# Expert tiles of an audio tower begun inside the last batch, tile maps with tiles on partitions, down weights loaded in another order

## The edit

After the routing of the fourteenth batch, VectorE finds the expert with the most rows so far. Its first six tiles are full by then, so they need neither map nor fill, and they become tiles 0 to 5. In the last batch, the gate and up products of tiles 0 and 1 stand between that batch's own operations; tiles 2 to 5 follow at once. The map of the other tiles is computed with one tile on each partition, turned by three transposes on TensorE and copied into a row. SyncE issues all nine fills, with loads of tiles 4 and 5 between them. The order in which down matrices are loaded and split changes, with other buffers and waits, and their processing moves to other places of the pipeline's step. Tile buffers are laid out anew, the PSUM banks of the tiles change, and the loops' first rounds are written out. The diff, cut to its core:

```diff
+EARLY = 6
...
+        FREE_Z = c2.at
...
+        FREE_B = c2.at
...
-        draw = lambda n: DRAW[n if n < 4 else 2 + n % 2]
...
+        draw = lambda n: raw_d[(0, 1, 2, 0, 2, 0, 3, 2)[n]]
...
+        EARLY_BUFFERS, LATE_BUFFERS = Carve(FREE_B), Carve(FREE_Z)
+        xin = [EARLY_BUFFERS((D,)) for _ in range(2)]
+        meta = [EARLY_BUFFERS((XW - D,)) for _ in range(6)]
...
+        ga = [LATE_BUFFERS((F,)) for _ in range(2)]
+        gaTh, gaTl = LATE_BUFFERS((FC, 128), f16), LATE_BUFFERS((FC, 128), f16)
+        yo = [LATE_BUFFERS((D,)) for _ in range(2)]
...
+        meta_of = lambda i, k: meta[i] if isinstance(i, int) and i in (4, 5) else meta[k]
...
-        DOWN = [4, 5, 6, 7, 0, 1, 2, 3]
+        DOWN = [4, 5, 2, 3, 6, 7, 0, 1]
...
-            with sp.Fori(0, B - 3) as c:
...
                     sp.wait_ge(s["a_h1"], B)
                 if n == 2:
                     sp.wait_ge(s["b_stacks"], B)
-                    sp.wait_ge(s["b_vz"], B)
-                if n == 3:
+                if n >= 2:
+                    sp.wait_ge(s["d_high"], n - 1)
+                if n in (3, 4, 5, 7):
+                    sp.wait_ge(s["d_split"], {3: 1, 4: 3, 5: 4, 7: 5}[n])
+                if n == 6:
                     sp.wait_ge(s["b_T_ps"], B * STACKS)
-                if n >= 4:
-                    sp.wait_ge(s["d_split"], n - 1)
                 sp.dma_start(draw(n).rearrange("p (c d) -> p c d", c=FC),
                              fWd[DOWN[n]].rearrange("(c p) d -> p c d", p=128)).then_inc(s[f"ld_wd{n % 2}"], 16)
 
+            shift_rows(LAST - 2)
+            keep_h2(LAST - 3)
+            def load_rows(i, row):
+                k = i % 4
+                sp.wait_ge((s["m_xT_ps0"], s["m_xT_ps1"])[k % 2], i // 2 + 1)
+                sp.dma_start(xin[k % 2], x_rows[ds(row, 128), 0:D]).then_inc((s["m_x0"], s["m_x1"])[k % 2], 16)
+
+            def load_meta(i, k, row):
+                if i >= 4:
+                    sp.wait_ge(s["m_y"], i - 2)
+                sp.dma_start(meta[i], x_rows[ds(row, 128), D:XW]).then_inc(s[f"m_meta{k}"], 16)
...
             load_down(0)
             load_down(1)
+            free_h2(LAST - 3)
             shift_rows(LAST - 1)
             keep_h2(LAST - 2)
             load_down(2)
-            free_h2(LAST - 2)
             load_down(3)
             load_down(4)
+            load_down(5)
+            free_h2(LAST - 2)
+            sp.wait_ge(s["m_early"], 1)
+            first = sp.value_load(first_e[0:1, 0:1], min_val=0, max_val=NE - 1)
+            load_rows(0, first * REGION)
+            load_meta(0, 0, first * REGION)
+            load_rows(1, first * REGION + 128)
+            load_meta(1, 1, first * REGION + 128)
+            load_down(6)
             shift_rows(LAST)
             keep_h2(LAST - 1)
-            load_down(5)
-            load_down(6)
             load_down(7)
             free_h2(LAST - 1)
+            load_rows(2, first * REGION + 256)
+            load_meta(2, 2, first * REGION + 256)
             keep_h2(LAST)
-
-
+            load_rows(3, first * REGION + 384)
+            load_meta(3, 3, first * REGION + 384)
+
+            def fill(*experts):
+                for e in experts:
+                    n = sp.value_load(counts[0:1, e:e + 1], min_val=0, max_val=B * S)
+                    sp.dma_start(x_rows[ds(n + e * REGION, 128), :], zer[:]).then_inc(s["m_fill"], 16)
+
+            sp.wait_ge(s["m_zero"], 1)
+            sp.dma_start(x_rows[PADROW:PADROW + 128, :], zer[:]).then_inc(s["m_fill"], 16)
             sp.wait_ge(s["m_counts"], 1)
-            sp.wait_ge(s["m_zero"], 1)
-            for e in range(NE // 2):
-                n = sp.value_load(counts[0:1, e:e + 1], min_val=0, max_val=B * S)
-                sp.dma_start(x_rows[ds(n + e * REGION, 128), :], zer[:]).then_inc(s["m_fill"], 16)
-            sp.dma_start(x_rows[PADROW:PADROW + 128, :], zer[:]).then_inc(s["m_fill"], 16)
+            fill(0, 1, 2, 3, 4, 5)
+            load_rows(4, first * REGION + 512)
+            load_meta(4, 0, first * REGION + 512)
+            fill(6, 7)
+            load_rows(5, first * REGION + 640)
+            load_meta(5, 1, first * REGION + 640)
             sp.wait_ge(s["m_fill"], 16 * (NE + 1))
...
+            sp.wait_ge(s["m_maps"], 2)
+
+            for i in range(EARLY, 8):
+                m_load(i, i % 4, i // 2)
...
+            G, U, XT, AT, Y = 1, 2, 5, (7, 6), 4
...
+            def m_up(i, par, e, which, chunks=range(DC)):
+                if which == 0:
+                    pe.wait_ge(s["m_xT"], i + 1)
+                    pe.wait_ge(s["m_silu"], i)
+                else:
+                    pe.wait_ge(s["m_a"], i)
+
+                for c in chunks:
+                    for n, (xp, wp) in enumerate(((xTh[par], WH), (xTh[par], WL), (xTl[par], WH))):
+                        last = mm(bank((G, U)[which], (F,)), xp[:, c], flat(wp[:, ds(e, 1), c, F * which:F * (which + 1)]),
+                                  start=(c == 0 and n == 0), stop=(c == DC - 1 and n == 2))
+                if DC - 1 in chunks:
+                    last.then_inc((s["m_g_ps"], s["m_u_ps"])[which], 1)
...
+            first = []
+
+            def m_begin(c):
+                if final(c):
+                    pe.wait_ge(s["w_split"], NE * DC)
+                    pe.wait_ge(s["m_early"], 1)
+                    first.append(pe.value_load(first_e[0:1, 0:1], min_val=0, max_val=NE - 1))
+                    m_transpose_x(0, 1, U)
+                    m_up(0, 0, first[0], 0)
+
+            def m_early_up(c, i, which, *chunks):
+                if final(c):
+                    m_up(i, i % 2, first[0], which, chunks)
+
+            def m_early_x(c, i):
+                if final(c):
+                    pe.wait_ge(s["m_xT"], i)
+                    m_transpose_x(i % 2, i // 2 + 1)
+
+            def m_early_a(c, i):
+                if final(c):
+                    m_transpose_a(i, i % 2)
+
             def step(m1, k0, k1, k2, k3):
                 z_weigh_values(m1, 2)
+                m_early_up(m1, 0, 1, 0)
                 z_scores(k0, 1, 0)
                 b_transpose(k1)
                 z_scores(k0, 3)
                 z_transpose_stacks(k0, 2)
                 z_scores(k0, 2)
                 c_context_back(m1, 1)
+                m_early_up(m1, 0, 1, 1)
                 z_scores(k0, 5)
                 b_project(k1, 0)
                 z_scores(k0, 4)
                 b_project(k1, 1)
                 z_scores(k0, 7, 6)
                 c_transpose_context(m1)
+                m_early_x(m1, 1)
                 z_scores(k0, 9)
                 a_transpose(k2)
                 z_scores(k0, 8)
                 c_output(m1, 1)
                 z_scores(k0, 11)
                 c_output(m1, 0)
+                m_early_a(m1, 0)
+                m_early_up(m1, 1, 0, 0)
                 z_scores(k0, 10)
                 a_project_q(k2)
                 a_project_k(k2, 0)
                 z_transpose_max(k0)
+                m_begin(k0)
                 a_project_k(k2, 1)
                 a_project_v(k2)
                 a_scores(k2)
                 z_shift(k0, 0, 1)
                 c_transpose_h2(m1)
+                m_early_up(m1, 1, 0, 1)
                 z_shift(k0, 2, 3)
                 c_logits(m1)
+                m_early_up(m1, 1, 1, 0, 1)
+                m_early_x(m1, 2)
...
+            def m_turn_maps():
+                pe.wait_ge(s["m_maps"], 1)
+                for n in range(3):
+                    last = tr(bank(0, (3 * TILES,))[0:1, TILES * n:TILES * (n + 1)], m_tab[0:TILES, n:n + 1], ident[0:TILES, 0:TILES])
+                last.then_inc(s["m_tab_ps"], 1)
...
                 for k in range(1, 5):
...
-
-            with pe.Fori(0, (TILES - 2) // 4 - 1) as j:
+                    if known is None:
+                        for n in {1: (1, 3), 2: (4,), 3: (5,), 4: ()}[k]:
+                            e[n] = expert(4 * j + n)
+                    elif k == 2:
+                        m_turn_maps()
+
+            m_four_steps(0, known={n: first[0] for n in range(EARLY)})
+            pe.wait_ge(s["m_maps"], 2)
...
+            def m_early_silu(c, i):
+                if final(c):
+                    m_silu(i, i, 0)
+
+            def m_early_a(c, i):
+                if final(c):
+                    m_copy_a(i)
+
+            def m_table(c):
+                if final(c):
+                    A(yo[1][:, 0:2], asc[:], ACT.Silu)
+
             def step(m1, k0, k1, k2, k3):
+                d_first_part(k1, 4)
                 z_copy_stack(k1, 2)
                 b_scale_qkv(k2, 0)
+                d_first_part(k1, 5)
                 c_copy_cx(k0)
-                d_first_part(k0, 7)
-                d_first_part(k1, 3)
+                d_first_part(k1, 6)
                 b_scale_qkv(k2, 1)
                 d_first_part(k2, 0, 1)
                 a_copy_x(k3)
                 a_bias(k3, 0)
                 a_bias(k3, 1)
+                m_early_a(k0, 0)
```

(215 more changed lines are left out.)

247 lines of the change are left out of this document (85 added, 162 removed).

## The computation

```python
logits = flat @ Wr                                   # flat: 4000 x 256, 8 experts
topv, topi = jax.lax.top_k(jax.nn.softmax(logits, axis=-1), K)   # K = 2
topv = topv / jnp.sum(topv, axis=-1, keepdims=True)
w = jnp.sum(jax.nn.one_hot(topi, E) * topv[..., None], axis=1)
g = jnp.einsum('td,edf->etf', flat, Wg)              # 256 -> 512
u = jnp.einsum('td,edf->etf', flat, Wu)
o = jnp.einsum('etf,efd->etd', jax.nn.silu(g) * u, Wd)
out = jnp.clip(residual + jnp.einsum('te,etd->td', w, o), -100.0, 100.0)
```

## The kernel as it stood

| what | value |
|---|---|
| median of 3 runs | 1039.54 us (1039.18 to 1039.93) |
| the profiled execution | 1038.92 us, span 1037.1 us |
| TensorE matmul busy | 910.5 us, 88% of the span |
| VectorE busy | 696.1 us, 67% |
| ScalarE busy | 524.9 us, 51% |
| chain that ended last | PE 76%, DVE 8%, DMA 6%, ACT 4%, issue 3% |
| busy TensorE, 655 to 675 us | 0.69, 0.00, 0.00, 0.66 us in the four stretches of 5 us |
| granted TensorE clock there | 0.59, 0.50, 0.50, 0.50 |

### Its profile

How to read it: one execution, slowest core, us unless ns; L and a number is a source line. 1 busy time by engine, 2 the same in 40 slices (tenths; PEclk the granted TensorE clock), 3 DMA queues, 4 the chain that set the end, 5 groups by cost and what they waited for, 6 DMA issues and landing times.

```text
span 1037.1 us, 22529 instructions
## 1 busy us (share of the span) xinstructions
PE 910.5 (88%) x6394; PEld 594.6 (57%) x6395; DVE 696.1 (67%) x1918; ACT 524.9 (51%) x1150; POOL 329.2 (32%) x519
## 2 busy tenths in 40 slices
PE   7999945899999999999899767199999999999950
PEld 2787834566666666666566433156666666666630
DVE  6789644789999999999898745444444454454425
ACT  3877522566666677677666545133333333333320
POOL 1000001234444444444344423223334334334330
PEclk7999976899999999999999878689999999999985
DMA  6322100001101110011111222323343333333439
GB/s 159 108 82 82 42 1 0 1 12 34 27 26 31 31 31 25 27 28 28 29 31 32 73 82 85 95 45 56 59 62 53 61 60 55 61 62 52 63 56 292
DMA packets 67926, 58.03 MB, mean 56 GB/s; under 512 B 25245, under 2 KB 59583, under 8 KB 67888
## 3 DMA queue, kind: packets, MB, share of 16 engines
q1 hardware_dynamic: 42440, 32.98, 12.1%
q0 software_dynamic: 18416, 17.96, 10.4%
q10 hardware_dynamic: 7032, 6.61, 2.0%
HBM read 29.76 MB, written 27.18 MB: 55 GB/s over the span
## 4 chain that ended last, share of the span: by engine, by line
PE 76%; DVE 8%; DMA 6%; ACT 4%; issue 3%; SPq 1%; POOL 1%; POOLq 0%; DVEq 0%; ACTq 0%
PE bank L876 17%; PE bank L891 9%; PE bank L564 6%; PE bank L604 4%; PE bank L712 4%; PE bank L750 3%; PE bank L737 3%; PE bank L734 3%; PE bank L677 3%; PE bank L883 3%; PE bank L708 3%; PE bank L630 2%; PE bank L775 2%; PE bank L759 2%; PE bank L793 2%
## 5 line engine op out<-in xcount | busy, mean ns | idle before, releaser
L876 PE MATMUL bank<-WH,pool 128*128 x560 | 190.9, 382 | 1.1 <-DVE pool L1702 1.1
L1715 DVE TENSOR_TENSOR pool<-bank,pool 128x256 f16<-128x256 f32 x140 | 52.9, 419 | 165.8 <-ACT pool L1148 163.4
L1487 DVE TENSOR_REDUCE pool<-bank 125x4 f32<-125x500 f32 x192 | 125.0, 673 | 12.4 <-PE bank L712 6.4
L1877 POOL DMA_INDIRECT h_rows<-pool x70 | 108.8, 1554 | 24.6 <-issue 24.6
L1057 ACT ACTIVATE pool<-bank 125x500 f32<-125x500 f32 x192 | 107.0, 614 | 10.4 <-PE bank L737 10.1
L876 PE MATMUL bank<-WL,pool 128*128 x280 | 106.9, 382 | 0.0
L891 PE MATMUL bank<-pool 128*128 x840 | 105.3, 274 | 1.8 <-DVE pool L1715 1.4
L1158 ACT ACTIVATE pool<-bank,pool 128x256 f32<-128x256 f32 x70 | 33.1, 473 | 124.8 <-PE bank L891 124.8
L891 PEld LDWEIGHTS bank<-pool 128*128 128x128 f16 x840 | 75.8, 97 | 35.5 <-issue 25.5
L1748 POOL TENSOR_TENSOR gate_p<-mhalf 1x1 f32<-1x1 f32 x134 | 26.4, 197 | 217.4 <-DMA h_rows<-pool 113.9
L1753 POOL TENSOR_TENSOR pool<-pool,mhalf 125x2 f32<-125x2 f32 x32 | 27.7, 865 | 209.8 <-DVE pool L1370 209.8
(11 more groups left out here) (262 smaller groups left out, 2003.1 us busy)
## 6 DMA issues: line engine op xcount, KB each, us to landing
pool<-x_rows SPq DMA_DIRECT2D x70, 128.0 KB, 2.3
pool<-in_L_ffn_Wg SPq DMA_DIRECT2D x16, 256.0 KB, 2.7
pool<-in_L_ffn_Wu SPq DMA_DIRECT2D x16, 256.0 KB, 3.0
pool<-in_L_ffn_Wd SPq DMA_DIRECT2D x8, 512.0 KB, 4.7
h_rows<-pool SPq DMA_DIRECT2D x16, 250.0 KB
pool<-h_rows SPq DMA_DIRECT2D x8, 448.0 KB
out<-pool ACTq DMA_DIRECT2D x8, 448.0 KB
pool<-x_rows SPq DMA_DIRECT2D x70, 6.0 KB, 1.6
```

The lines of the kernel that those rows point to most:

```text
L876: last = mm(bank((G, U)[which], (F,)), xp[:, c], flat(wp[:, ds(e, 1), c, F * which:F * (which + 1)]), start=(c == 0 and n == 0), stop=(c = ...
L1487: V.tensor_reduce(heads_, bank(RING[n % 2], (2, 2, T), parts=T), AX.X, ALU.max).then_inc(s["b_s_max"], 1)
L1715: last = V.tensor_tensor(gaTl[:, half], bank((3, 5)[n], (2, 128)), gaTh[:, half], ALU.subtract)
L1877: P.indirect_dma_start(out=h2_rows, out_offset=bass.IndirectOffsetOnAxis(ap=meta[k].bitcast(i32)[:, NE:NE + 1], axis=0), in_=yo[par], in_o ...
```

## Timing with the edit

Faster: a run takes 2.9% less time than it did.

| | before | after |
|---|---|---|
| median | 1039.74 us (1039.18 to 1040.78, 4 runs) | 1009.51 us (1006.78 to 1011.59, 4 runs) |
| ratio of the times | | 0.9707, 95% interval 0.9682 to 0.9731 |
| profiled execution | 1038.92 us, span 1037.1 | 1006.78 us, span 1005.0 |

The account below looks back on a forecast made before the run. Bounds: the steady tile stream, whose length stays, and the emptiness ahead of it. The gap's 27 us less 3 and 4 leaves 20; weights' order adds 9: 1039.5 - 20 - 9 = 1010.5, called 1010 us, range 1002 to 1019.

Parts of the forecast that it names:

- The gap of 27 us vanishes: Between TensorE's last routing product and first down product: early tiles 0 and 1 let them follow at once, saving 27 us.
- The weights' order gives 9 us: In the two batches ahead: earlier down-weight loads recover most of a 6.87 us wait and about 2 of 4.86 us.
- The inserted work costs the last batch 3 us: In the last batch: twenty-four matmuls, transposes, function switches and copies do not all fit idle gaps, costing about 3 us.
- The chase behind the first down product costs 4 us: Tiles 1 to 6: chased by VectorE's map chain, SyncE's DMA issues and the fills' transfer, costing about 4 us.
- Six tiles cover the preparation: At the tiles' start: six tiles at 4.62 us cover about 28 us, enough for the rest of the preparation work.
- The way to the other side that was named: ScalarE waits before the last two batches' softmax, and late fills stalling tiles 4 to 7, give 1042 us; slower 0.03.

## Looking back

### Why the prediction was right, and where two of its terms were not

The kernel went from 1039.74 to 1009.51 us (forecast 1010). The main cause is the emptiness ahead of the expert tiles. Before, TensorE's last routing product and the first down product of a tile were 27.26 us apart; afterwards they are 0.06 us apart. The next seven tiles give back 6.3 us of that, so about 21 us remain. The new order of the down weights brings the other 10.

- **The gap of 27 us vanishes: right.** Two ingredients do it. With the six tiles known beforehand, but their work placed behind the last batch, the gap is 11.06 us and the kernel takes 1016.5 us. With tiles 0 and 1 inside the batch it is 0.06 us, and the kernel takes 1009.5. So knowing full tiles early is worth 16.2 us of the gap, and filling the batch's idle time about 7 us of the time (11.0, less 4.2 that come back because map, fills and loads then chase the tiles). The new form of the map was not tried alone; before the change the old map was complete 5.6 us ahead of the load of the first tile's rows, and the transfer of the fills ended only 0.7 us ahead of that load.
- **The weights' order gives 9 us: right.** Alone it took the kernel to 1031.61 us (ratio 0.9905), and the stretch of the trace around it fell by 67.03 - 57.22 = 9.8 us. TensorE's wait of 6.87 us behind ScalarE, which waited for a down matrix, became gaps of about 1 us; its wait of 4.86 us for a small shift DMA became 2.87. The remaining gain is work behind those waits that no longer starts late and at the half clock.
- **The inserted work costs the last batch 3 us: wrong; it cost nothing.** The last batch got shorter, 29.72 to 28.33 us, although 24 matmuls, transposes and three ScalarE table loads of 1.28 us came into it. They fit into waits. With the weights' order alone it takes 29.51, and with the early work moved behind it 29.54, 1.2 us more than with the insertion. Some 0.9 of it lies after the routing products of the batch before, 18.42 us with the weights' order alone and 17.52 with the early products. The windows there, first with the weights' order alone, then after the change (start and end in us, length, busy us and count of PE, PEld, DVE, ACT and POOL, granted clock, DMA share, GB/s):

```profile
643.00:647.00 4.00, 2.41 (x12) 2.08 (x12) 0.67 (x3) 1.38 (x5) 1.26 (x4) 0.74 0.16 45
647.00:649.20 2.20, 0.46 (x5) 0.46 (x5) 1.99 (x11) 0.49 (x2) 0.00 (x0) 0.50 0.10 35
```

```profile
640.00:643.00 3.00, 2.65 (x18) 1.67 (x17) 1.53 (x8) 2.49 (x8) 1.26 (x4) 1.00 0.28 67
643.00:645.50 2.50, 1.84 (x14) 0.94 (x13) 2.17 (x12) 2.43 (x4) 0.00 (x0) 1.00 0.59 157
```

  In these two kernels without early products the granted clock had fallen, to 0.55 and 0.50 (the level of 1.2 GHz), when TensorE came to the eight matmuls of the routing logits, which lie on the path. They took 1.76 us with the weights' order alone; after the change, at 1.00 (2.4 GHz), they took 1.04. That is 0.7 of the 0.9 us. But the early products are not what it takes to keep that clock: in the kernel before, without them, it was still 1.00 there. The three, before, weights' order alone, after:

```profile
652.99 1.04 PE L793 MATMUL bank<-Wr,pool 128*125 128x8 f32 x8 [0.76 <-ACT pool L1080]
```

```profile
644.79 1.76 PE L797 MATMUL bank<-Wr,pool 128*125 128x8 f32 x8 [0.77 <-ACT pool L1084]
```

```profile
642.01 1.04 PE L837 MATMUL bank<-Wr,pool 128*125 128x8 f32 x8
```

  From the routing products of the batch before to its own, the last batch of the kernel before took 656.66 - 639.29 = 17.37 us, 0.15 less than the 17.52 after the change. So it is shown that the insertion cost nothing; that it saved 1.2 us holds only against the two kernels whose clock had fallen. With six empty matmuls in the last batch's wait for a small shift DMA, the stretch behind it ran at the full clock and was 2.2 us shorter, but the next wait took both back; where the other 0.3 us of the 1.2 come from stays open. Behind such a wait the clock was low: in the batch ahead of the last, the granted clock was 0.50 from the end of the shift wait on, from 592.10 to 596 us before the change and from 590.22 to 594 after. The Trainium skill, page "TensorE: Matmul & The Clock Gate", section "HAM oscillation — how this bites in real kernels", says that a wait for DMA can drop TensorE to the half rate, so that the work behind it starts cold. The trace agrees in these two places.
- **The chase behind the first down product costs 4 us: the right mechanism, mis-sized.** Seven steps take 32.07 us before and 38.38 after, so it cost 6.3. Three waits hold 1.81 + 1.73 + 1.71 = 5.25 us of it: for the copy of tile 2's rows, for the copy of tile 1's activations behind the map chain on VectorE, and for tile 4's rows, loaded behind six fills. But they can't be taken away one by one: with all three shortened the kernel took 1009.58 us, no less than before that edit, because tile 7's rows came late instead (seven steps of 39.97 us). SyncE, which works in order, sat from 663.32 to 671.62 us in a wait until an add to the output had let go of a small buffer. With two more such buffers the wait was gone, the seven steps took 35.38 us, and the kernel 1005.12 us. The Trainium skill, page "DMA: Bandwidth & Descriptors", section "Anatomy of one DMA — SWDGE (gpsimd) path", says that the DMA engines do not wait on semaphores; the wait is made on the issuing sequencer, ahead of the dispatch. The trace agrees: the load behind the wait was not issued in those 8.3 us.
- **Six tiles cover the preparation: right.** No tile after tile 5 waits for map or fills in the trace after, and from the eighth down product to the end both kernels take the same, 321.11 and 321.07 us. A tile takes 4.58 us in the timeline and not 4.62 (the start of the fifth down product was read from another view), so six cover 27.5 us.

The sum of the terms between landmarks is 9.9 + 1.4 + 27.2 - 6.3 = 32.2 us, against 1037.1 - 1005.0 = 32.1 of the two profiled spans. The medians differ by 30.2: the profiled run was the fastest of its kernel, and other kernels' profiled runs reach the same untouched code up to 2.5 us later. The forecast had 27 - 3 - 4 + 9 = 29: its errors of +4.4 us in the last batch and -2.3 in the chase partly cancelled. That the median lies within 0.5 us of the forecast is partly luck. The way to the other side that was named, new waits of ScalarE for down matrices, did occur (7.10 us idle ahead of one matrix at 619.95 us in the kernel after), but TensorE was busy for 3.9 us of that stretch, and the last batch did not grow.

### What to carry to other kernels

When a stage waits for data-dependent preparation (counts, a map, padding), look for a part of it that is certain to be complete earlier (here fourteen batches place 7000 rows in eight regions, so the fullest holds at least 875, more than the 768 of six tiles), start with as many such pieces as cover the preparation, and place the first of them in the idle time of the stage before; here the first half of that idea was worth 16 us of the gap and the second 7 us of time. Spread them where the main engine is thin: here they cost the last batch nothing. On an engine that issues DMAs in order, each wait for a buffer delays every load behind it: before one stall is shortened, look at which wait in that order comes next, and give the first pieces buffers of their own.

### What the runs showed of the hardware that was not expected

- At the thin end of the last batch the granted clock was 0.50 to 0.55 in the eight logits matmuls of two kernels (1.76 and 1.84 us), and 1.00 in those of two others just as thin there (the kernel before and the one with empty matmuls, 1.04 us each). With early products among them it was 1.00 as well. One profile of each kernel does not tell what decided between the two.
- Switching ScalarE's function set took a table load of 1.28 us; the one ahead of the routing's exponential lay beside other waits. From the logits' matmuls to the routing products 3.23 us passed with and without it (642.01 to 645.24; before, 652.99 to 656.22).
- Untouched code at about 560 us was reached between 559.91 and 562.46 us in seven profiled runs, a spread as large as some of the effects here; distances between landmarks within a trace resolve more. They scatter too: from the eighth down product to the end the seven took 319.67 to 321.15 us.
